# Moving the q/k/v projections of a three-layer attention and expert kernel into the attention of the preceding batch, with split q and k placed by SBUF transfers

**Profiler page.** The page is one execution under the profiler, slowest core; times in us unless marked ns, Lnnn a source line. Parts: engine busy times, 40 slices in busy tenths (PEclk is TensorE's granted clock), DMA queues, the critical chain, the costliest instruction groups (busy, mean ns, idle before and its releaser), DMA issues.

```text
span 1765.8 us, 35203 instructions
## 1 busy us (share of the span) xinstructions
PE 1551.6 (88%) x11712; PEld 654.0 (37%) x11712; DVE 950.9 (54%) x2443; ACT 1362.4 (77%) x1793; POOL 117.9 (7%) x167
## 2 busy tenths in 40 slices
PE   3599999989999865999999999965899999989999
PEld 3322222236666551222222222234322322256665
DVE  6866666754555494222222222158667667554554
ACT  3599999986556325999999999927799999956554
POOL 2100000000000083000000000002000000000000
PEclk9899999999999876999999999979899999989999
DMA  2000000000000000000000000000000000000000
GB/s 102 2 1 0 0 0 0 0 1 0 1 0 0 1 0 1 1 1 0 0 0 0 0 0 0 1 0 1 2 1 0 0 0 0 1 7 7 12 12 12
DMA packets 2371, 7.48 MB, mean 4 GB/s; under 512 B 640, under 2 KB 768, under 8 KB 1920
## 3 DMA queue, kind: packets, MB, share of 16 engines
q1 hardware_dynamic: 2304, 6.60, 1.0%
HBM read 4.50 MB, written 2.10 MB: 4 GB/s over the span
## 4 chain that ended last, share of the span: by engine, by line
PE 49%; ACT 21%; issue 14%; DVE 12%; ACTq 1%; POOL 1%; DMA 1%; DVEq 1%; POOLq 0%; SPq 0%
ACT probs L628 20%; PE PS L496 15%; PE PS L379 12%; PE PS L511 7%; PE PS L406 6%; PE PS L363 5%; DVE oT L952 2%; DVE probs L821 1%; DVE oT L833 1%; DVE stage L939 1%; DVE qk_all L846 1%; PE PS L325 1%; DVE oT L839 1%; PE PS L472 1%; PE PS L338 1%
## 5 line engine op out<-in xcount | busy, mean ns | idle before, releaser
L628 ACT ACTIVATE probs<-PS 128x1024 f32<-128x1024 f32 (+3 forms) x1280 | 1033.4, 976 | 70.8 <-PE PS L406 59.4
L379 PE MATMUL PS<-probs,VS 128*32 128x512 f32 (+3 forms) x5120 | 602.1, 543 | 26.0 <-DVE oT L952 23.1
L406 PE MATMUL PS<-EQ,EK 64*128 64x512 bf16 (+3 forms) x2560 | 385.1, 354 | 44.7 <-ACT probs L628 30.0
L406 PEld LDWEIGHTS PS<-EQ,EK 64*128 64x128 bf16 x2560 | 99.1, 93 | 466.0 <-ACT probs L628 396.8
L496 PE MATMUL PS<-qk_all,w_ffn 128*128 128x512 f32 x544 | 244.5, 603 | 0.0
L979 DVE TENSOR_TENSOR probs<-probs,seen 128x512 f32<-128x512 f32 x256 | 175.0, 684 | 92.0 <-ACT probs L628 89.5
L379 PEld LDWEIGHTS PS<-probs,VS 128*32 128x32 f32 x5120 | 102.0, 108 | 207.9 <-issue 118.0
L952 DVE STREAM_TRANSPOSE oT<-PS 128x512 f32<-128x512 f32 x96 | 68.5, 714 | 202.5 <-PE PS L379 202.2
L363 PE MATMUL PS<-ident_bf,stage 128*128 128x128 bf16 x1536 | 122.1, 226 | 48.5 <-DVE stage L939 47.9
L363 PEld LDWEIGHTS PS<-ident_bf,stage 128*128 128x128 bf16 x1536 | 90.6, 101 | 170.1 <-DVE stage L939 57.1
L652 ACT ACTIVATE qk_all<-PS 128x512 f32<-128x512 f32 x128 | 74.7, 596 | 96.6 <-PE PS L496 96.3
(11 more groups left out here) (130 smaller groups left out, 1165.5 us busy)
## 6 DMA issues: line engine op xcount, KB each, us to landing
x_all<-x_in SPq DMA_DIRECT2D x2, 1024.0 KB, 6.2
x_out<-x_all SPq DMA_DIRECT2D x8, 256.0 KB, 2.0
w_ffn<-w_ffn_in SPq DMA_DIRECT2D x1, 1986.0 KB, 10.5
w_attn<-w_attn_in SPq DMA_DIRECT2D x1, 256.0 KB, 11.3
ident<-ident_in SPq DMA_DIRECT2D x1, 64.0 KB, 4.5
rope<-rope_in SPq DMA_DIRECT2D x1, 32.0 KB, 6.9
rows<-rows_in SPq DMA_DIRECT2D x1, 1.0 KB, 4.8
gains<-gains_in SPq DMA_DIRECT2D x1, 12.0 KB, 4.4
```

The source lines that it names most:

```text
L379: ins = nc.tensor.matmul(O_bank[32 * h:32 * h + 32, off:GW], VS[:, par, i, h, :], probs[:, (2 * n + h // 2) % (2 * P_RING), h % 2, off:GW] ...
L406: ins = nc.tensor.matmul(S_ring[ring(u, par)][:, hh, off:GW], keys, queries, start=True, stop=not hidden)
L628: nc.scalar.activation(probs[:, u % (2 * P_RING), :, off:GW], S_ring[ring][:, :, off:GW], ACT.Exp, scale=SCALE).then_inc(s["exp_done"], 1)
```

**Old kernel.**

| what | value |
|---|---|
| time, median of 3 | 1769.24 us (1767.03 to 1769.67) |
| profiled execution | 1767.86 us, span 1765.8 us |
| PE, PEld busy | 1551.6 us (88%), 654.0 us (37%) |
| ACT, DVE, POOL busy | 1362.4 us (77%), 950.9 us (54%), 117.9 us (7%) |
| granted TensorE clock, mean | 0.963 |
| DMA | 2371 packets, 7.48 MB |

**Computes.**

```python
# 16 heads of 8 channels; T = 1024, C = 128, B = 4
q, k = (rms(q), rms(k))            # per head; rope after it in the middle layer
scores = jnp.einsum('bhtd,bhsd->bhts', qh, kh) * scale
attn = jax.nn.softmax(scores, axis=-1)      # causal in the first and third layer
y = jnp.einsum('bhts,bhsd->bhtd', attn, vh)
...
x = L0_attn_x
x = x + 0.5 * _L0_ffn_ref(_layernorm(x, axis=-1), ...)
x = x + _L0_attn_ref(_layernorm(x, axis=-1), ...)
x = x + 0.5 * _L0_ffn_ref(_layernorm(x, axis=-1), ...)
```

**Change tried.** The four batches of the three layers become twelve cycles of four rounds. All instructions are written out, without loops. The projection of a cycle's batch is cut into twelve pieces (`fills_of`), which TensorE takes at fixed places of the attention of the cycle before; only that of the first batch is done alone, and that of the middle layer's first batch is done among the experts of the first layer. Its element-wise work goes to GpSimd (normalising, squares, scaling, rope) and VectorE, and the square roots become a logarithm and an exponential with one correction. Normalised q and k are transposed once in f32, split into three bf16 parts in `QS`, and 28 SBUF-to-SBUF transfers a round, issued by SyncE, copy the parts to the rows of `EQ` and `EK`. The middle layer's exponentials take three banks in two alternating sets of three; in the causal layers the narrow steps take all four heads in one exponential. The output product of the middle layer also takes places in the next cycle. The diff, cut to its core:

```diff
+            for r in range(layer * B * HGS, (layer + 1) * B * HGS):
+                for n, (_, _, off, diagonal) in enumerate(STEPS[causal]):
+                    plan.value_of[r, n] = len(plan.values)
+                    plan.values.append((r, n))
+                    if diagonal:
+                        plan.masked[r, n] = len(plan.masked)
+                    w = GW - off
+                    if not causal:
+                        stream += [(r, n, h) for h in range(HH)]
+                    elif w > GW // 2:
+                        for pair in range(2):
+                            plan.units.append(Unit(2 * ring, 2, w, [(r, n, 2 * pair + hh, hh, 0, w) for hh in range(2)]))
+                            ring = (ring + 1) % 3
+                    else:
+                        plan.units.append(Unit(2 * ring, 2, 2 * w, [(r, n, h, h % 2, h // 2 * w, w) for h in range(HH)]))
+                        ring = (ring + 1) % 3
+            for k in range(0, len(stream), 3):
+                some = stream[k:k + 3]
+                plan.units.append(Unit(k // 3 % 2 * 3, len(some), GW, [(*x, j, 0, GW) for j, x in enumerate(some)]))
...
+def fills_of(cycle):
+    fills = {}
+    if cycle + 1 < CYCLES and cycle + 1 != B:
+        k = cycle + 1
+        fills = {(0, 1): ("X", k, 0), (0, 2): ("Q0", k, 0), (0, 3): ("Q1", k, 0), (1, 0): ("V", k, 0), (1, 1): ("X", k, 1),
+                 (1, 2): ("Q0", k, 1), (1, 3): ("Q1", k, 1), (2, 0): ("V", k, 1), (2, 1): ("QT", k, 0), (2, 2): ("KT", k, 0),
+                 (3, 0): ("QT", k, 1), (3, 1): ("KT", k, 1)}
+    if B <= cycle - 1 < 2 * B:
+        fills |= {(3, 2): ("Y", cycle - 1, 0), (3, 3): ("Y", cycle - 1, 1)}
+    if cycle in (B - 1, CYCLES - 1):
+        fills[3, 2] = ("W", cycle, 0)
+    return fills
...
+            sp.wait_ge(cleared, 5)
+            for r in range(NR):
+                k, hg, par = r // HGS, r % HGS, r % 2
+                if hg == 0:
+                    sp.wait_ge(s["qs_ready"], k + 1)
+                if r >= 2:
+                    sp.wait_ge(s["s_ready"], plan.last_unit[r - 2, len(STEPS[causal_of(r - 2)]) - 1] + 1)
+                for pair in range(2):
+                    c = (HH * hg + 2 * pair) * D
+                    for w, (E_, parts) in enumerate(((EQ, Q_PARTS), (EK, K_PARTS))):
+                        for slot, part in enumerate(parts):
+                            sp.dma_start(E_[slot:P:SLOTS, par, pair, :], QS[k % 2][c:c + 2 * D, w, part, :]).then_inc(copied[par], 16)
+                if hg == 0:
+                    sp.wait_ge(s["sh_ready"], k + 1)
+                for pair in range(2):
+                    for hh in range(2):
+                        a = 2 * (HH * hg + 2 * pair + hh)
+                        sp.dma_start(EQ[SLOT * hh + SHIFT:SLOT * hh + SHIFT + 2, par, pair, :],
+                                     SH[k % 2][a:a + 2, :]).then_inc(shifted[par], 16)
...
-                def stage_transpose(m, w, pair, bank=T_bf):
-                    if bank is T_bf:
-                        pe.wait_ge(s["t_free"], m)
-                    for t in range(TB):
-                        ins = nc.tensor.transpose(
-                            bank[:, t * P:(t + 1) * P],
-                            stage[:, w, t * HH + 2 * pair:t * HH + 2 * pair + 2, :].rearrange("p h r -> p (h r)"),
-                            ident_bf[:, :])
-                    ins.then_inc(s["t_ready"], 1)
...
-                        for pair in range(2):
-                            u = 2 * n + pair
-                            v = ring_before(u, par)
-                            if v >= 0 or not first:
-                                pe.wait_ge(s["exp_done"], g * U + v + 1)
-                            hidden = large and diagonal
-                            for hh in range(2):
-                                rows_of = slice(SLOT * hh, SLOT * (hh + 1))
-                                keys = EK[rows_of, par, pair, i * P:(i + 1) * P]
-                                queries = EQ[rows_of, par, pair, c * GW + off:(c + 1) * GW]
-                                ins = nc.tensor.matmul(S_ring[ring(u, par)][:, hh, off:GW], keys, queries, start=True,
-                                                       stop=not hidden)
...
+            def maxima(k, units):
+                m, done = maxima_of(k)
+                causal = LAYERS[k // B][1]
+                if units:
+                    pe.wait_ge(s["exp_done"], units)
+                with pe.If(over_limit[0 if causal else 1]):
...
+            def scores(u):
+                unit = plan.units[u]
+                if unit.after_exp:
+                    pe.wait_ge(s["exp_done"], unit.after_exp)
+                for r, n, h, j, col, w in unit.pieces:
+                    if n == 0 and h == 0:
+                        pe.wait_ge(copied[r % 2], 16 * N_COPIES * (r // 2 + 1))
+                        pe.wait_ge(shifted[r % 2], 16 * N_SHIFTS * (r // 2 + 1))
+                    c, i, off, _ = STEPS[causal_of(r)][n]
+                    pair, hh = h // 2, h % 2
+                    rows_of = slice(SLOT * hh, SLOT * (hh + 1))
+                    ins = nc.tensor.matmul(PS[:, unit.bank + j, col:col + w], EK[rows_of, r % 2, pair, i * P:(i + 1) * P],
+                                           EQ[rows_of, r % 2, pair, c * GW + off:(c + 1) * GW], start=True, stop=True)
+                ins.then_inc(s["s_ready"], 1)
+
+            def attend(run):
+                first, end = plan.run_units[run]
+                for u in range(first, end):
+                    scores(u)
+                    for r, n in plan.due.get(u, []):
+                        values(r, n)
+                    for r, n, h, *_ in plan.units[u].pieces:
+                        if h != HH - 1:
+                            continue
+                        turn = turns(r, n)
+                        what = fills_of(r // HGS).get((r % HGS, turn))
+                        if what:
+                            fill(what)
+                        if what and what[0] == "KT" and what[2] == 1:
...
-                            nc.scalar.activation(probs[:, u % (2 * P_RING), :, off:GW], S_ring[ring][:, :, off:GW], ACT.Exp,
-                                                 scale=SCALE).then_inc(s["exp_done"], 1)
...
+                    act.wait_ge(s["s_ready"], u + 1)
+                    if unit.after_pv:
+                        act.wait_ge(s["pv_done"], unit.after_pv)
+                    nc.scalar.activation(probs[:, unit.slot:unit.slot + unit.banks, 0:unit.width],
+                                         PS[:, unit.bank:unit.bank + unit.banks, 0:unit.width], ACT.Exp,
+                                         scale=SCALE).then_inc(s["exp_done"], 1)
...
-                def split(g, *pieces):
...
-                    if 0 in pieces:
-                        for w, k in ((0, Q_H), (1, K_H)):
-                            v.tensor_copy(slots(w, k), whole[w].unsqueeze(2).broadcast_to(three)).then_inc(s["split_step"], 1)
-                        v.tensor_copy(stage[:, 0, :, SHIFT * D:SHIFT * D + 2],
-                                      shift[:, bass.ds(g, 1), :, :].rearrange("p g a b -> p (g a) b")).then_inc(s["split_step"], 1)
-                    if 1 in pieces:
-                        for w, k in ((0, Q_H[0]), (1, K_H[0])):
-                            dve.wait_ge(s["split_step"], n + 1 + w)
-                            v.tensor_tensor(rest[:, w, :, :], whole[w], one(w, k), ALU.subtract).then_inc(s["split_step"], 1)
-                    if 2 in pieces:
-                        for w, k in ((0, Q_M), (1, K_M)):
-                            dve.wait_ge(s["split_step"], n + 4 + w)
-                            v.tensor_copy(slots(w, k), rest[:, w, :, :].unsqueeze(2).broadcast_to(two)).then_inc(s["split_step"], 1)
-                    if 3 in pieces:
-                        for w, k, m in ((0, Q_L, Q_M[0]), (1, K_L, K_M[0])):
-                            dve.wait_ge(s["split_step"], n + 6 + w)
-                            v.tensor_tensor(one(w, k), rest[:, w, :, :], one(w, m), ALU.subtract).then_inc(s["split_step"], 1)
...
-                def take_q(m, par, pair, bank=T_bf):
-                    dve.wait_ge(s["t_ready"], m + 1)
-                    v.tensor_copy(EQ[:, par, pair, :], bank).then_inc(s["t_free"], 1)
-
-                def take_k(m, par, pair, bank=T_bf):
-                    dve.wait_ge(s["t_ready"], m + 1)
-                    v.tensor_copy(EK[:, par, pair, :], bank).then_inc(s["t_free"], 1)
...
+                    w = ("QT", "KT").index(kind)
+                    m = 4 * k + 2 * a + w
+                    part = [QS[k % 2][:, w, j, a * GW:(a + 1) * GW] for j in range(3)]
+                    if k >= 2:
+                        for par in range(2):
+                            dve.wait_ge(copied[par], 16 * N_COPIES * HGS * (k - 1) // 2)
+                    if w == 1 and ffn:
```

(185 more changed lines are left out.)

1668 lines of the change are left out of this document (821 added, 847 removed).

**Outcome.** Change in run time: +0.84%.

The kernel takes 1784.06 us (1782.74 to 1784.74, 4 runs) against 1769.04 us: a ratio of 1.0084 (95% interval 1.0072 to 1.0097), 0.8% slower, where 1645 us had been forecast. Its profiled span is 1783.0 us, against 1765.8.

The account below looks back on a forecast made before the run. Projection stretches had no engine busy throughout; ScalarE, with TensorE close, bound middle attention. 1769 - 194 (projection) + 20 (middle layer) + 15 + 15 (causal layers) + 20 (experts) = 1645 us, with 1590 to 1715 holding it 8 times in 10.

Parts of the forecast that it names:

- the allowance for attention: Inside attention: each causal layer was to take 325 us instead of 310, the middle layer 480 instead of 460.
- The price of a transfer: q and k transfers: 0.48 us an issue, 28 in 13.4 us, hidden except at a batch's first round.
- The alternative that the forecast named: DMA queue: 0.83 us an issue adds about 125 us, kernel about 1770 us or more; slower by over 0.2%: 0.09.
- The exposed part of a new batch: Causal cycle ends: transfers begin only after the last split, TensorE awaits exponentials; layer 325 us instead of 310.
- the low clock of the old projection stages: Three stretches outside attention and experts, 78, 90 and 96 us: no engine busy throughout, TensorE clock 0.69 to 0.92.
- Wider exponentials: Middle layer: 170 fewer exponentials, estimated 0.1 us fixed each, save some 17 us.
- TensorE's trade inside attention: Nearly even: 36.0 us of transposes in the middle window against 34 to 55 us of projection a layer.
- The projection stages: Outside attention and experts: 194 of 264 us gone, leaving the first batch and stage changes.
- the experts with projection beside them: First experts: twelve projection pieces among them add 20 us.
- the start: Kernel start: the first batch's projection alone, with the filling of EQ and EK behind it, put at 60 us.
- the change from the first experts to the middle layer: Outside attention and experts: part of some 10 us of stage changes that were to stay.

**Why the prediction was wrong.**

The forecast was 1645 us, 7% faster; the kernel took 1784 us, 0.8% slower. The step that failed is the allowance for attention. Each causal layer was given 15 us, for the wait for the exponentials ahead of the branch at the end of a batch and for the transfers of a new batch, which begin only after its last split; the middle layer was given 20 us, for fuller rounds, and nothing for its changes of batch. Attention grew by 53, 65 and 51 us, 169 where 50 had been allowed, which is most of the miss of 139 us. The rounds inside a batch have a small part in it: they took 20.6 and 30.7 us, and 16 rounds of these lengths would make layers of about 330 and 491 us (an estimate), where 325 and 480 had been forecast and 363, 359 and 525 were measured.

The main cause of the slowdown is that at the changes of batch TensorE runs empty, for the transfers of the new batch and at the branch ahead of them. With five of six q and k transfers and that branch with its wait left out, the changed kernel took 1667.6 us, 116.4 us less. That kernel leaves out work that the result needs, so it shows what these two cost, not a time to be had. In it TensorE's score products waited 31.7 us for transfers, where they had waited 93.2, and the 37.4 us of stops behind the branch were gone. These are 98.9 of the 116.4 us, 78.8 of them at changes of batch. The other 17 us are not assigned; the lower clock behind the stops may be among them.

- **The price of a transfer.** The forecast took 0.48 us from issue to issue, read from the loads from HBM at the start. A burst of six small SBUF-to-SBUF transfers took 3.75 us, 0.63 us each, and 28 took 17.6 to 19.8 us where 13.4 had been reckoned. What this difference alone is worth was not measured. The alternative that the forecast named, 0.83 us an issue with every causal round at least 23.2 us long, did not come true either: inside a batch causal rounds took 20.6 us both with 28 transfers and with 8. (Its 1770 us also added 125 us to a sum that already held 30 us for the same layers; from the forecast's own terms it is about 1740.) The exception is the last batch of a causal layer, which carries no projection: there a round took 18.3 us (372.65 to 390.90) with 28, which took 18.2 us to issue, and 16.8 us (348.14 to 364.96) with 8. It is the issues that count: with a sixteenth of the bytes the kernel took 1783.9 us. The Trainium skill (DMA: Bandwidth & Descriptors, Issuing engines are not separate DMA queues) calls the sequencer's time to initiate a DMA "usually small relative to the DMA itself". Here one issue is 0.59 us against 2.0 us to landing, three tenths of it, so for one transfer the trace agrees; for 28 in a row the issues are the longer part.
- **The exposed part of a new batch.** In this kernel its transfers can only start when the last split is done, in the batch's last round. One batch's took from 239.1 to 258.1 us, and TensorE stood still for 6.4 us. The forecast had named this wait and priced it too low: a causal cycle of four rounds took 95.7 us, 18 more than before, while 325 us a layer allowed 4; a middle cycle took 130.1, 15 more, while 480 us allowed 5. With 8 transfers a round instead of 28, and nothing else changed, the kernel took 1717.5 us.
- **Two causes at one place.** TensorE also waits for all exponentials and passes a branch there, which is not taken; at nine changes of batch it then stood for 3.9 to 5.1 us, 37.4 us in all. With this wait and branch alone left out, 13.6 us came back, and the waits for transfers grew from 93.2 to 119.5 us; with 8 transfers a round alone 66.5 us came back, and with both left out 116.4. In the middle layer, where a cycle took 130.1 us, 8 transfers a round alone left it at 130.5, no branch alone at 128.6 to 131.5, and with both gone it took 124.7. Reckoning each cost by itself misses this: either one stops TensorE, and part of the other lies in its shadow. The forecast named both and gave neither a price of its own.
- **The clock.** After the stops shown here TensorE works at its lower level, 1.2 instead of 2.4 GHz: eight value products took 1.89 us instead of 1.05. The mean granted clock of causal attention fell from 0.99 to 0.91. The forecast had named the low clock of the old projection stages (0.69 to 0.92), but its sum had nothing for low clocks behind the new stops. The Trainium skill (TensorE: Matmul & The Clock Gate, What's actually happening) describes the two levels, 1.2 GHz after idleness and 2.4 GHz under work, and these rows agree.
- **Wider exponentials.** They were to save 17 us from an estimated fixed part of 0.1 us. Back to back, 44 over three banks took 1.380 us each, 0.460 us a bank, and the kernel before took 0.459: nothing was saved. The two sets of three banks cost besides: two banks with three buffers, and values taken four units later instead of two, in the middle layer gave 1763.1 us, 20.9 us less, and that kernel is 0.4% faster than the one before. It took the middle cycle from 130.1 to 124.6 us, with all transfers and the branch in place, so in the middle layer the loss at a change of batch depends on the banks and the lag too. Whether this adds to what fewer transfers and no branch give there was not tried. The Trainium skill (ScalarE: Activation LUTs, What ACT_TABLE_LOAD costs) states 186 ns plus 0.833 ns an element, with about 93 ns overlapped between back-to-back instructions. An estimate from that page leaves 93 ns fixed and some 16 us to save, with 0.43 us for the 512 elements of a third bank; measured were 0.46 us more for the third bank, which eats up the fixed part, and the measurement decides.
- **The pieces.** TensorE's trade inside attention was called nearly even. With both causes above out of the way, doing one of two or four matmuls in each piece from the third batch on took 38.7 us of busy time from TensorE and 34.9 us from the kernel; a causal round went from 20.6 to 18.7 us and a middle one from 30.7 to 29.3. So the pieces cost nearly their full time. In the middle layer a round inside a batch is 30.7 us where it was 29.4 before (32 exponentials of 0.919 us).
- **What held.** The projection stages did go: time outside attention and experts fell by 176 us, where 194 had been forecast, and the experts with projection beside them grew by 16 us, where 20 had been. The missing 18 us are the start, 69 us for 60, and the change from the first experts to the middle layer, 19 us for some 10 in all; there TensorE waited 14.2 us for transfers. The last experts grew by 8 us, for which the forecast had nothing.

**What to carry to other kernels.**

Reckon small transfers by the count of issues on their queue, from rows of transfers of the same kind, and compare the sum with the time between the producer's last write and the first use, not with the mean round. Where several waits meet at one place of a period, take them away together before judging one: alone, part of each hides behind the others. And put work into the order of an engine that is nearly full only at its full price: here 34.9 of 38.7 us. Three buffers made into two wider ones are not free either; the edit that took them back gave 20.9 us.

**What the runs showed of the hardware.**

- An SBUF-to-SBUF transfer of 32 KB and one of 2 KB both took 0.589 us of issue at the median, and 0.63 us from one to the next; the shift transfers of 4 KB took 2.45 us for four, 0.61 each. The first loads from HBM had taken 0.48, one of them of 32 KB too. Why the SBUF-to-SBUF ones cost more was not tried.
- A stop of TensorE of 4 to 6 us at a batch change was followed by products at half speed, and so was a shorter stop at the branch (1.71 us, and 0.81 us ahead of it).
- A branch that is not taken, behind a wait for all exponentials, left TensorE idle nine times for 3.9 to 5.1 us, 37.4 us in all. With both left out these stops were gone; the two were not taken apart.
- Exponentials from PSUM, back to back, cost the same per bank over two and over three banks: 0.459 and 0.460 us.
